# Deep attention with the scores of both head halves issued as one alternating burst, and a new order of the steps on every engine

## The diff under test

The two halves of the scores become one step: both masks first, then 64 matmuls that alternate between even and odd heads, with one count at the end. Each half gets semaphores of its own for maximum, bias, exponentials, reciprocal, normalisation and both sides of the turned probabilities. Every engine gets a new order. The weighted sum of the values is split in two, with half a query projection behind each part, and is done a round earlier. Cut to its core:

```diff
-                def scores(n, e):
+                def scores(n):
...
-                    if e == 0:
-                        pe.wait_ge(d_kT, m + 1)
-                        pe.wait_ge(d_qT, m + 1)
-                        if n:
-                            pe.wait_ge(d_carry, m)
+                    pe.wait_ge(d_kT, m + 1)
+                    pe.wait_ge(d_qT, m + 1)
                     if n:
-                        pe.wait_ge(d_pT, 2 * m - 1 + e)
+                        pe.wait_ge(d_carry, m)
+                        for e in range(2):
+                            pe.wait_ge(d_pT[e], m)
...
-                    nc.tensor.matmul(ps[:, 6 + e, :], identb[:, :], mask.to_broadcast([P, PAIRS, 2 * WIN]), start=True, stop=False)
+                    for e in range(2):
+                        nc.tensor.matmul(ps[:, 6 + e, :], identb[:, :], mask.to_broadcast([P, PAIRS, 2 * WIN]), start=True, stop=False)
                     for c in range(PAIRS):
                         for w in range(NQ):
-                            ins = nc.tensor.matmul(ps[WIN * w:WIN * w + WIN, 6 + e, 64 * c:64 * c + 64],
...
+                            for e in range(2):
+                                at = slice(64 * e, 64 * e + 64)
+                                ins = nc.tensor.matmul(ps[WIN * w:WIN * w + WIN, 6 + e, 64 * c:64 * c + 64],
...
                     ins.then_inc(d_sim, 1)
...
                 def step(k):                      # TensorE
 
-                    scores(k, 0)
-                    project_queries(k + 1, 0)
-                    scores(k, 1)
-                    project_queries(k + 1, 1)
-                    values(k - 1)
-                    turn_keys(k + 1)
-                    turn_p(k, 0)
+                    turn_p(k, 1)
                     project_out(k - 1)
+                    project_keys(k + 2, 1)
+                    turn_x(k - 1)
                     project_keys(k + 2, 0)
-                    turn_x(k - 1)
-                    project_keys(k + 2, 1)
                     project_values(k + 1, 0)
                     turn_queries(k + 1)
-                    turn_p(k, 1)
+                    turn_p(k, 0)
                     project_values(k + 1, 1)
+                    scores(k + 1)
+                    values(k, 0)
+                    project_queries(k + 2, 1)
+                    values(k, 1)
+                    project_queries(k + 2, 0)
+                    turn_keys(k + 2)
...
                 def step(k):                      # ScalarE
-                    probabilities(k, 0)
+
                     squares(0, k + 1, d_q_ps, d_sq_q)
                     keep_out(k - 1)
                     keep_keys(k + 1)
-                    probabilities(k, 1)
+                    keep_p(k, 1)
+                    probabilities(k, 0)
                     squares(1, k + 2, d_k_ps, d_sq_k)
-                    keep_p(k, 0)
                     keep_x(k - 1)
                     keep_queries(k + 1)
-                    keep_p(k, 1)
+                    keep_p(k, 0)
                     keep_values(k + 1)
+                    probabilities(k + 1, 1)
...
                 def step(k):                      # VectorE
+
                     row_max(k, 0)
+                    scale_keys(k + 1)
                     bias(k, 0)
-                    row_max(k, 1)
-                    scale_keys(k + 1)
-                    inverse(k, 0)
-                    bias(k, 1)
-                    normalise(k, 0)
+                    inverse(k, 1)
+                    normalise(k, 1)
                     rotate(0, k + 1, d_rot_q)
                     residual(k - 1)
                     squared_norm(0, k + 1, d_sq_q, d_ssq_q)
-                    inverse(k, 1)
-                    normalise(k, 1)
+                    inverse(k, 0)
+                    normalise(k, 0)
                     squared_norm(1, k + 2, d_sq_k, d_ssq_k)
                     rotate(1, k + 2, d_rot_k)
+                    row_max(k + 1, 1)
+                    bias(k + 1, 1)
...
                 def step(k):                      # GpSimd
+
                     add_keys(k + 1)
                     add_queries(k + 1)
+                    norm_queries(k + 1)
                     copy_out(k - 1)
-                    norm_queries(k + 1)
                     norm_keys(k + 2)
```

More of the change, by code:

```diff
@@ L784, in build @@
         (d_q_ps, d_k_ps, d_v_ps, d_sq_k, d_sq_q, d_sum_k, d_sum_q, d_ssq_k, d_ssq_q, d_rot_k, d_rot_q, d_k_add, d_rn_k, d_rn_q, d_k, d_q,
-         d_v, d_vw0, d_vw1, d_vnext0, d_vnext1, d_qT_ps, d_kT_ps, d_qT, d_kT, d_sim, d_max, d_bias, d_p, d_rden, d_scaled, d_pT_ps, d_pT, d_oT_ps, d_oT,
+         d_v, d_vw0, d_vw1, d_vnext0, d_vnext1, d_qT_ps, d_kT_ps, d_qT, d_kT, d_sim, d_oT_ps, d_oT,
          d_y, d_x1, d_xT_ps, d_xT, d_xc, d_rope) = (
             sem("d_" + x) for x in ("q_ps", "k_ps", "v_ps", "sq_k", "sq_q", "sum_k", "sum_q", "ssq_k", "ssq_q", "rot_k", "rot_q", "k_add",
-                                    "rn_k", "rn_q", "k", "q", "v", "vw0", "vw1", "vnext0", "vnext1", "qT_ps", "kT_ps", "qT", "kT", "sim", "max", "bias",
-                                    "p", "rden", "scaled", "pT_ps", "pT", "oT_ps", "oT", "y", "x1", "xT_ps", "xT", "xc", "rope"))
+                                    "rn_k", "rn_q", "k", "q", "v", "vw0", "vw1", "vnext0", "vnext1", "qT_ps", "kT_ps", "qT", "kT", "sim", "oT_ps", "oT", "y", "x1", "xT_ps", "xT", "xc", "rope"))
         d_vw, d_vnext = (d_vw0, d_vw1), (d_vnext0, d_vnext1)
+        d_max, d_bias, d_p, d_rden, d_scaled, d_pT_ps, d_pT = (
+            [sem(f"d_{x}{e}") for e in range(2)] for x in ("max", "bias", "p", "rden", "scaled", "pT_ps", "pT"))
         (e_xg, e_xt_ps, e_var, e_rstd, e_xn, e_xnT_ps, e_xnT, e_gate, e_a, e_ge, e_h, e_y, e_x2, e_x2T_ps, e_xs, e_xc) = (
@@ L807, in rounds @@
         def rounds(step):
-            for k in range(-2, T + 1):
+            for k in range(-3, T + 2):
                 step(k)
@@ L935, in norm_queries @@
                     if n:
-                        pool.wait_ge(d_p, 2 * (T * l + n))
+                        pool.wait_ge(d_p[0], T * l + n)
+                        pool.wait_ge(d_p[1], T * l + n)
                     nc.gpsimd.tensor_tensor(out=D_rn[:, 0, :], in0=D_ssq[:, 0, :], in1=half[:, 0:HEADS], op=ALU.pow).then_inc(d_rn_q, 1)
@@ L1020, in project_keys @@
                         return
-                    if n and c == 0:
+                    if n and c:
                         pe.wait_ge(d_kT, T * l + n)
@@ L1024, in project_keys @@
                     ins = project(1, c, n)
-                    if c:
+                    if c == 0:
                         ins.then_inc(d_k_ps, 1)
@@ L1069, in scores @@
                     m = T * l + n
-                    if e == 0:
-                        pe.wait_ge(d_kT, m + 1)
-                        pe.wait_ge(d_qT, m + 1)
-                        if n:
-                            pe.wait_ge(d_carry, m)
+                    pe.wait_ge(d_kT, m + 1)
+                    pe.wait_ge(d_qT, m + 1)
                     if n:
-                        pe.wait_ge(d_pT, 2 * m - 1 + e)
+                        pe.wait_ge(d_carry, m)
+                        for e in range(2):
+                            pe.wait_ge(d_pT[e], m)
                     mask = mask_win[:, n % TB:n % TB + 1, :]
-                    at = slice(64 * e, 64 * e + 64)
-                    nc.tensor.matmul(ps[:, 6 + e, :], identb[:, :], mask.to_broadcast([P, PAIRS, 2 * WIN]), start=True, stop=False)
+                    for e in range(2):
+                        nc.tensor.matmul(ps[:, 6 + e, :], identb[:, :], mask.to_broadcast([P, PAIRS, 2 * WIN]), start=True, stop=False)
                     for c in range(PAIRS):
                         for w in range(NQ):
-                            ins = nc.tensor.matmul(ps[WIN * w:WIN * w + WIN, 6 + e, 64 * c:64 * c + 64],
-                                                   D_qT[at, c, WIN * w:WIN * w + WIN], D_kT[at, n % 2, c, WIN * w:WIN * w + 2 * WIN],
-                                                   start=False, stop=(c == PAIRS - 1))
+                            for e in range(2):
+                                at = slice(64 * e, 64 * e + 64)
+                                ins = nc.tensor.matmul(ps[WIN * w:WIN * w + WIN, 6 + e, 64 * c:64 * c + 64],
+                                                       D_qT[at, c, WIN * w:WIN * w + WIN], D_kT[at, n % 2, c, WIN * w:WIN * w + 2 * WIN],
+                                                       start=False, stop=(c == PAIRS - 1))
                     ins.then_inc(d_sim, 1)
@@ L1090, in turn_p @@
                         return
-                    pe.wait_ge(d_scaled, 2 * (T * l + n) + e + 1)
+                    pe.wait_ge(d_scaled[e], T * l + n + 1)
                     for j in range(PAIRS // 2):
@@ L1094, in turn_p, with values @@
                         ins = nc.tensor.transpose(ps[:, 6 + e, P * j:P * j + P], D_p[:, at:at + P], ident[:, :])
-                    ins.then_inc(d_pT_ps, 1)
```

(41 more changed lines are left out.)

## The computation

```python
def attn_layer(x, Wqkv, qs, ksc, Wo):            # 16 heads of 64, window 32
    q, k, v = jnp.split(x @ Wqkv, 3, -1)
    q = l2norm(q) * qs ; k = l2norm(k) * ksc      # then rotary tables on q and k
    ...
    sim = jnp.einsum('bhwie,bhwje->bhwij', bq, bk2) * QK_SCALE   # 32 queries, 64 keys
    sim = jnp.where(mask, -jnp.finfo(sim.dtype).max, sim)
    attn = jax.nn.softmax(sim, -1)
    out = jnp.einsum('bhwij,bhwje->bhwie', attn, bv2)
    return out @ Wo
for i in range(DEPTH):                            # DEPTH = 6
    x = attn_layer(shift_tokens(x), ...) + x
    x = ffn_layer(shift_tokens(x), ...) + x
```

## The kernel as it stood

| | before |
|---|---|
| median of 3 runs | 4914.65 us (4905.18 to 4916.91) |
| profiled execution, its own time | 4900.16 us |
| profiled execution, span | 4898.4 us |
| mean granted clock of TensorE | 0.956 |
| PE busy | 4382.4 us (89%) |
| ACT busy | 3403.0 us (69%) |
| DVE busy | 3355.5 us (69%) |
| POOL busy | 2242.2 us (46%) |

### Its profile

How to read it: one execution, slowest core, us unless ns; L and a number is a source line. 1 busy time by engine, 2 the same in 40 slices (tenths; PEclk the granted TensorE clock), 3 DMA queues, 4 the chain that set the end, 5 groups by cost and what they waited for, 6 DMA issues and landing times.

```text
span 4898.4 us, 169315 instructions
## 1 busy us (share of the span) xinstructions
PE 4382.4 (89%) x68987; PEld 3042.4 (62%) x68987; DVE 3355.5 (69%) x6986; ACT 3403.0 (69%) x9956; POOL 2242.2 (46%) x1185
## 2 busy tenths in 40 slices
PE   6999987759999799998899988999889998899986
PEld 4888864436666566665566665666656666566664
DVE  5777776567777477774677756777557775577765
ACT  4666642338888388884688856888658886488872
POOL 0000000026666266662566635666346664366652
PEclk9999988879999899999999998999989999999998
DMA  1000000012222022221222211222112222022221
GB/s 55 1 2 2 1 19 0 0 30 65 69 70 68 29 62 70 64 71 36 59 69 65 72 45 50 67 68 71 54 34 70 71 65 70 23 71 66 69 66 49
DMA packets 167610, 243.73 MB, mean 50 GB/s; under 512 B 41180, under 2 KB 65440, under 8 KB 165664
## 3 DMA queue, kind: packets, MB, share of 16 engines
q1 hardware_dynamic: 166816, 232.71, 17.9%
HBM read 27.06 MB, written 4.19 MB: 6 GB/s over the span
## 4 chain that ended last, share of the span: by engine, by line
PE 42%; ACT 24%; issue 12%; DVE 3%; POOL 2%; ACTq 0%; DVEq 0%; DMA 0%; POOLq 0%; SPq 0%
PE ps L1016 13%; ACT arena L1262 11%; PE ps L1116 8%; PE ps L1082 8%; ACT arena L1246 4%; ACT arena L1225 3%; ACT arena L1287 3%; PE ps L1205 3%; PE ps L1190 3%; PE ps L1191 3%; PE ps L1079 2%; ACT arena L1274 1%; PE ps L1054 1%; PE ps L1126 1%; ACT XT L1281 1%
## 5 line engine op out<-in xcount | busy, mean ns | idle before, releaser
L1262 ACT ACTIVATE arena<-ps,arena 128x64 f32<-128x64 f32 x3072 | 1197.3, 418 | 256.1 <-DVE arena L1394 256.0
L1016 PE MATMUL ps<-Wqkv,XS 128*128 128x512 f32 x2304 | 1222.2, 633 | 70.0 <-ACT XT L1281 36.3
L949 POOL TENSOR_TENSOR arena<-arena 128x1024 f32<-128x1024 f32 x192 | 452.1, 2355 | 882.9 <-DVE arena L1357 882.9
L1262 ACT ACTIVATION_READ_ACCUMULATOR arena<-ps,arena 128x1 f32 x3072 | 673.3, 219 | 0.0
L937 POOL TENSOR_TENSOR arena<-arena,half 128x16 f32<-128x16 f32 x192 | 563.0, 2932 | 126.4 <-ACT arena L1262 112.4
L929 POOL TENSOR_TENSOR arena<-arena,half 128x16 f32<-128x16 f32 x192 | 556.7, 2899 | 75.5 <-DVE arena L1368 75.5
L1016 PEld LDWEIGHTS ps<-Wqkv,XS 128*128 128x128 f32 x2304 | 375.5, 195 | 289.2 <-issue 219.9
L1116 PEld LDWEIGHTS ps<-arena 64*64 64x64 f32 x24576 | 392.4, 136 | 212.4 <-issue 211.9
L1365 DVE TENSOR_REDUCE floored<-arena 128x16 f32<-128x1024 f32 x384 | 466.7, 1215 | 78.1 <-ACT arena L1225 77.8
L1116 PE MATMUL ps<-arena 64*64 64x32 f32 x24576 | 422.2, 221 | 73.7 <-issue 68.4
L1082 PEld LDWEIGHTS ps<-arena 64*32 64x32 f32 x24576 | 364.8, 107 | 181.2 <-issue 180.1
(11 more groups left out here) (182 smaller groups left out, 7943.0 us busy)
## 6 DMA issues: line engine op xcount, KB each, us to landing
arena<-arena SPq DMA_DIRECT2D x1152, 128.0 KB
arena<-arena SPq DMA_DIRECT2D x768, 64.0 KB, 2.1
Wqkv<-in_L_ffn_Wqkv SPq DMA_DIRECT2D x7, 1536.0 KB, 6.6
Wo<-in_L_ffn_Wo SPq DMA_DIRECT2D x7, 512.0 KB, 7.4
X<-in_L_attn_x SPq DMA_DIRECT2D x4, 512.0 KB, 6.1
out_x<-X SPq DMA_DIRECT2D x8, 256.0 KB, 2.3
out_x<-arena SPq DMA_DIRECT2D x8, 256.0 KB, 2.2
W<-in_L_ffn_W SPq DMA_DIRECT2D x6, 341.0 KB
```

The costliest lines, as they stand in the source:

```text
L949: nc.gpsimd.tensor_tensor(out=D_qk[:, 0, :], in0=D_t1[:, 0, :], in1=D_t2[:, 0, :], op=ALU.add).then_inc(d_q, 1)
L1016: return nc.tensor.matmul(ps[:, 2 * j + c, :], XS[:, n * P:n * P + P], Wqkv[:, at], start=True, stop=True)
L1262: ins = nc.scalar.activation(D_p[:, 64 * at:64 * at + 64], ps[:, 6 + e, 64 * c:64 * c + 64], ACT.Exp, bias=D_bias[:, at:at + 1], scale=D_r ...
```

## Expected

A loop shared by TensorE and ScalarE was to bound each of 192 rounds: 17.2 us against 16.7, 96 us more in all, less about 10 us from layer tails; forecast 5000 us, range 4820 to 5110 us.

## On the chip

Run time went up by 7.1%.

| | before | after |
|---|---|---|
| median | 4909.91 us (4 runs) | 5254.07 us (5253.75 to 5261.01, 4 runs) |
| ratio, 95% interval | 1 | 1.0705 (1.0684 to 1.0725) |
| profiled execution, its span | 4898.4 us | 5252.5 us |
| mean granted clock of TensorE | 0.956 | 0.942 |

A forecast was written before the change was run, and what follows sets the result against it.

The forecast's parts named there:

- one loop with TensorE: Deep-layer rounds: ScalarE's work, except the values copy of about 1.0 us, stands in sequence with burst, maximum and bias; slower, chance 0.64.
- the prediction's terms: ScalarE's added time per round: burst 2.6 us, maximum to first exponential 1.0, handovers about 0.3, less 1.0 for the values copy.
- The period of a round before: Length of one deep-layer round in the kernel before: about 16.7 us, read from six residuals in 100 us.
- the burst stays near 2.6 us: Joint score step on TensorE: two masks, 0.38 us or less each, and 2.06 us of matmuls, taken as bound by issue.
- the loop runs scores, maximum, bias, exponentials, 17.0 us: Round after the change: 14.1 - 1.0 + 2.6 + 1.0 with about 0.3 us for two handovers, 17.0 us.
- TensorE's stalls would fall partly into slack: TensorE's stalls on issue, partly hidden in the new loop, take the round from 17.0 to 17.2 us.
- shorter tails of the layers: Ends of the layers: shorter tails may return about 10 us in all.
- The other side: Row halves overlap, burst about 1.4 us, loop 15.9 us, 0.8 us less per round, about 4760 us; faster had chance 0.28.

## Review

### Why the direction was right and the size wrong

**The main cause.** The changed kernel puts each half of the query projection behind half of the weighted sum of the values. ScalarE's next large step after the first exponentials, the squares of the queries, needs the whole projection, and so stood waiting for TensorE: 353.6 us in all against 74.3 us before. With the projection put back ahead of the weighted sum, and nothing else, the kernel took 5015.9 us in place of 5254.07 us; 4.8 of the 7.05 per cent are this. In that run TensorE's stalls inside the weighted sum, in which it waited for nothing that the profile shows, fell as well, from 162.3 to 25.1 us. But with the two halves of the scores issued apart, the same move took the kernel from 5097.89 to 4889.28 us, and the stalls fell by only 54 us, so most of it is the place of the projection. The remaining 2.3 per cent, and a little more, come from issuing the two halves of the scores as one: 4889.28 us is 0.9968 of the time before. The rest of the new order costs nothing that shows. The two parts do not simply add: the halves apart without the moved projection gave back 3.15 per cent.

**That it would be slower, because ScalarE gets into one loop with TensorE: right in part.** Idle time of ScalarE grew with its work nearly unchanged (busy 3389.5 against 3403.0 us). The wait for burst, maximum and bias is there: 2.40 us in one round of the changed kernel, where the prediction's terms make 2.9 us, with a burst 0.5 us too long. The wait for the query projection, which came on top, is not in the prediction.

**The period of a round before, 16.7 us, from six residuals (the sum that ends a round's attention) in 100 us: mis-sized, and the largest error.** These six are (first and last):

```profile
2009.97 0.29 DVE L1421 TENSOR_TENSOR arena<-X,ps 128x128 f32<-128x128 f32 x1 [1.72 <-PE ps L1126]
...
2089.23 0.29 DVE L1421 TENSOR_TENSOR arena<-X,ps 128x128 f32<-128x128 f32 x1 [0.47 <-PE ps L1126]
```

Five rounds lie between them, 15.85 us each; over a whole layer of the kernel before, 31 rounds take 488.9 us, 15.8 us each. A count of six in a stretch of 100 us fits any period between 14.3 and 20 us. At 0.9 us too much in 192 rounds, some 170 us of the cost were taken away before the sum began. The round after was put at 17.2 us and is 17.7 us on average, some 100 us more; the two errors together are about the miss of 254 us.

**That the burst stays near 2.6 us because small matmuls are bound by issue at 16 ns: wrong.** It takes 2.1 us with its masks, and a matmul 11.7 ns. The weighted sum's 15.9 ns was no floor for the scores. With the 64 even scores ahead of the 64 odd ones in the same step, the 128 matmuls took 1.89 us in the timeline, in place of 1.57 us in turn. In the Trainium skill the page TensorEngine Tiling (Array Packing), section Key Properties, has that tiles of the array can load weights and multiply in parallel. The 1.57 against 1.89 us agree with this, but the weighted sum alternates row halves too, and took 15.9 ns all the same; what sets its rate was not tested.

**That the loop runs scores, maximum, bias, exponentials, 17.0 us: wrong step, though one round read from the trace takes 17.05 us.** That the two numbers meet is luck. The prediction's 17.0 us are 14.1 us of work of ScalarE and 2.9 us of idle time; the round has 13.8 us of work, 2.40 us of idle time before the first exponential, and 0.83 us of waiting for the query projection, which the prediction left out altogether. The predicted loop appears only once the projection is moved ahead of the weighted sum, and there a round takes 16.26 us.

**That TensorE's stalls would fall partly into slack, 0.2 us more and so 17.2 us: mis-sized.** They lie between the scores and the query projection, in the middle of the chain, and grew from 68.4 to 162.3 us. The average round came to 17.7 us. With the halves put back in sequence, with one count for both, the stalls were 57.5 us and the kernel took 1.0451 times as long as the kernel before; with a count for each half it took 1.039 times as long. So the single count cost at most 0.6 per cent as long as the projection stood behind the weighted sum. What of the rest is stalls and what the joint wait for both banks was not taken apart by a run. With the projection moved, the bias is a part too, the small VectorE product ahead of the exponentials: while the scores are one burst, 35 of 384 biases take over 0.5 us in place of 0.17 us, and 6 with the halves apart.

**That shorter tails of the layers return about 10 us: not seen.** From the last residual of a layer to the first of the next it took 141 us before and 143 us after.

**The other side, a burst of 1.4 us that makes a round 15.9 us: its first half came true.** The burst did shrink, to 1.5 us without its masks, but it was no gain in either order. In the old order it made the kernel 1.0837 times as long. There the bias fell behind a long GpSimd sum in 169 of 384 cases and ended with it. That lengthened the biases by 289 us, of some 400 us lost; that it is the cause is read from the trace, as no run took it away.

### What to carry to other kernels

Take the period of a loop from the first and last of many equal events, not from a count in a short stretch. When an order of steps is changed, follow for each engine the step after the one that seems critical, and ask where its input now stands on the engine that makes it; here a projection placed behind the weighted sum cost more than the burst that the change was about. A quicker burst on one engine is worth only what the chain behind it lets through, and the moment at which it ends can decide which of two other engines goes first.

### What the runs showed of the hardware that was not expected

A VectorE product of 128x8 numbers that starts just after a GpSimd sum of 128x1024 numbers ends with that sum: 2.24 us instead of 0.17 us, 186 times of 384 when the even scores came ahead of the odd ones in the joint step. In the Trainium skill the page SBUF — State Buffer, section SBUF: two separate sides, says of a VectorE operation with two SBUF inputs and a GpSimd operation that reads SBUF that "the other fully blocks" once one has the shared port pair for its whole instruction. The trace agrees: all 186 began inside the sum, and ended 0.02 to 0.03 us after it. A product that began 0.18 us ahead of the sum was not held, one that began 0.12 us behind it was. That the hold is the cause of that kernel's extra time is read from its trace; no run took it away.

Small matmuls seem to lose time right behind a burst of other small ones: the same 128 matmuls of the weighted sum lost 162.3 us to "issue" in all behind the alternating burst, and 25.1 us with two projections of about 1 us each in between. The profile does not say what "issue" stands for in these gaps.
